# Row maxima in a decoder kernel: their transfer issued by ScalarE instead of SP

### Which function is being tuned?

```python
scores = jnp.einsum('bhqd,bhkd->bhqk', q, k) / math.sqrt(DK)
scores = jnp.where(mask == 0, jnp.float32(-1000000000.0), scores)
probs = jax.nn.softmax(scores, axis=-1)
x = jnp.einsum('bhqk,bhkd->bhqd', probs, v)
x = x.transpose(0, 2, 1, 3).reshape(query.shape[0], query.shape[1], D)
return x @ Wo.T + bo
```

### Which lines change?

SP no longer sends the maxima. Right behind its copy ScalarE waits for that copy's semaphore, in the first three steps also for the filling of the query rows, and issues the same transfer on its own queue. `send_max` and its two calls are gone; buffers and semaphores are the same.

```diff
-            def send_max(n, half):
-
-                sp.wait_ge(mT_ready, 2 * n + half + 1)
-                sp.dma_start(stackQ[MAX_ROW:ALL_ROWS, n % 3, half * HH:(half + 1) * HH, :], mT[:, half, :])\
-                    .then_inc(m_loaded[half], 16)
-
...
                 for i in range(lo - 2, hi):
-                    if lo <= i:
-                        send_max(i, 1)
                     if i + 2 < hi:
                         send_parts(i + 2)
-                    if lo <= i + 1 < hi:
-                        send_max(i + 1, 0)
...
                 act.activation(mT[:, half, :], psA.bitcast(BF16)[0:NPART * HH, 0:S], ACT.Copy)\
                     .then_inc(mT_ready, 1)
+                act.wait_ge(mT_ready, 2 * n + half + 1)
+                if n < 3:
+                    act.wait_ge(q_rows_ready, n + 1)
+                act.dma_start(stackQ[MAX_ROW:ALL_ROWS, n % 3, half * HH:(half + 1) * HH, :], mT[:, half, :])\
+                    .then_inc(m_loaded[half], 16)
```

### What does the profiler show before the change?

The page is one execution under the profiler, slowest core; times in us unless marked ns, Lnnn a source line. Parts: engine busy times, 40 slices in busy tenths (PEclk is TensorE's granted clock), DMA queues, the critical chain, the costliest instruction groups (busy, mean ns, idle before and its releaser), DMA issues.

```text
span 807.4 us, 16423 instructions
## 1 busy us (share of the span) xinstructions
PE 619.4 (77%) x6031; PEld 467.9 (58%) x6032; DVE 524.6 (65%) x1767; ACT 334.0 (41%) x712; POOL 208.3 (26%) x250
## 2 busy tenths in 40 slices
PE   4789989999999575578688603679999997347993
PEld 2567756666555363467687602457766654235992
DVE  3656898998986268876544123776799972574544
ACT  2155656666777232123232201245666664002440
POOL 5111111222221223045435076511111101015421
PEclk9999999999999696769888955898999998556997
DMA  4833443333333000035645414433333312001310
GB/s 124 193 89 94 114 111 81 80 82 80 82 81 95 26 1 26 1 82 150 181 117 134 109 42 114 105 84 80 81 82 81 82 28 79 1 4 49 99 35 26
DMA packets 66609, 64.76 MB, mean 80 GB/s; under 512 B 7977, under 2 KB 60898, under 8 KB 63650
## 3 DMA queue, kind: packets, MB, share of 16 engines
q1 hardware_dynamic: 63602, 57.68, 27.5%
q0 software_dynamic: 2928, 6.04, 3.7%
HBM read 51.14 MB, written 12.06 MB: 78 GB/s over the span
## 4 chain that ended last, share of the span: by engine, by line
PE 41%; DVE 21%; DMA 12%; issue 12%; POOL 7%; ACT 3%; SPq 3%; POOLq 0%; DVEq 0%; ACTq 0%
PE ps L649 5%; DMA slot_rows<-x_dram,tok 5%; PE ps L670 5%; PE ps L627 5%; DVE ps L1284 3%; DMA stackK<-k_parts_dram 3%; DMA stackQ<-mT 3%; PE ps L953 2%; PE ps L652 2%; PE ps L841 2%; POOL slot_rows L1870 2%; PE ps L682 2%; PE ps L631 2%; PE ps L927 2%; POOL arena L1885 2%
## 5 line engine op out<-in xcount | busy, mean ns | idle before, releaser
L1070 ACT ACTIVATE arena<-ps 128x512 f32<-128x512 f32 (+1 forms) x320 | 172.7, 553 | 81.5 <-PE ps L652 33.9
L649 PE MATMUL ps<-stackQ,stackK 76*128 76x256 bf16 (+1 forms) x640 | 142.4, 268 | 14.8 <-DMA stackQ<-mT 14.0
L627 PE MATMUL ps<-stackK,stackQ 73*128 73x256 bf16 (+1 forms) x640 | 128.9, 274 | 14.0 <-DMA stackK<-k_parts_dram 14.0
L1288 DVE TENSOR_REDUCE mx<-ps 128x2 f32<-128x256 f32 (+1 forms) x192 | 110.4, 596 | 43.3 <-PE ps L631 27.5
L1284 DVE CUSTOM_DVE_ANT_0 ps<-ps,given 128x256 f32<-128x256 f32 x256 | 101.1, 451 | 6.1 <-PE ps L627 6.0
L649 PEld LDWEIGHTS ps<-stackQ,stackK 76*128 76x128 bf16 x640 | 59.9, 99 | 67.6 <-issue 24.4
L670 PE MATMUL ps<-arena,v_aug 128*32 128x256 f32 (+1 forms) x1280 | 94.8, 370 | 1.9 <-ACT arena L1070 1.0
L1856 POOL TENSOR_TENSOR rstd<-var_eps,neg_half 128x2 f32<-128x2 f32 x36 | 25.6, 710 | 220.4 <-DVE var_eps L1377 166.5
L627 PEld LDWEIGHTS ps<-stackK,stackQ 73*128 73x128 bf16 x640 | 64.3, 103 | 22.1 <-DMA stackK<-k_parts_dram 14.8
L1870 POOL DMA_INDIRECT slot_rows<-x_dram,tok x40 | 49.1, 1227 | 79.6 <-DVE tok L1528 69.5
L652 PE MATMUL ps<-givenT,ident_b 128*128 128x256 bf16 x256 | 63.7, 274 | 0.0
(11 more groups left out here) (287 smaller groups left out, 1200.0 us busy)
## 6 DMA issues: line engine op xcount, KB each, us to landing
stackQ<-q_parts_dram SPq DMA_DIRECT2D x60, 192.0 KB
stackK<-k_parts_dram SPq DMA_DIRECT2D x20, 576.0 KB
wg_b<-in_L_ffn_wg SPq DMA_DIRECT2D x16, 256.0 KB, 3.7
wu_b<-in_L_ffn_wu SPq DMA_DIRECT2D x16, 256.0 KB, 4.2
wd_b<-in_L_ffn_wd SPq DMA_DIRECT2D x16, 256.0 KB, 4.6
q_parts_dram<-q_parts SPq DMA_DIRECT2D x60, 64.0 KB
k_parts_dram<-k_parts SPq DMA_DIRECT2D x20, 192.0 KB
slot_y_dram<-y_rows SPq DMA_DIRECT2D x32, 80.0 KB, 2.5
```

What stands on the lines that cost most here:

```text
L627: mm = pe.matmul(dst, stackQ[0:KEY_ROWS, buf, h, qb * P:(qb + 1) * P], stackK[0:KEY_ROWS, buf, h, 0:kw], start=True, stop=kind in (KEYS, G ...
L649: mm = pe.matmul(dst, stackK[:, buf, h, kb * P:(kb + 1) * P], stackQ[:, buf, h, q0:S], start=True, stop=kind == KEYS)
L1070: act.activation(probsT[:, unit % 3, i:i + 2, q0:S], psE[:, at % 3, :].rearrange("p (h q) -> p h q", h=2)[:, :, q0:S], ACT.Exp, scale=SCAL ...
L1288: mm = dve.tensor_reduce(mx[:, qb, h:h + 2], psM[:, at % 3, :].rearrange("p (h k) -> p h k", h=2)[:, :, 0:kw], AX, ALU.max, negate=True)
```

### What were the times without the change?

| | |
|---|---|
| time, median of 3 | 809.66 us (806.19 to 820.7) |
| time of the profiled execution | 809.11 us |
| its span | 807.4 us |
| mean granted TensorE clock | 0.866 |
| TensorE matmul busy | 619.4 us (77%) |
| VectorE busy | 524.6 us (65%) |
| ScalarE busy | 334.0 us (41%) |
| GpSimd busy | 208.3 us (26%) |
| chain that ended last, steps on the transfer of the maxima | 3% |

### Faster or slower?

Run time went up by 3.0%.

The changed kernel takes 831.72 us against 814.0 us (median of four runs each); the ratio is 1.0304, 95% interval 1.0235 to 1.0373. The ratios in this document use fast runs alone, and two of the four runs before (818.33 and 820.7 us) were slow ones, so this ratio compares with 806.19 and 809.66 us. Against the 13 later runs of the kernel before (median 811.86 us) the changed kernel's median is 2.4% more. It is slower, and outside the range given. The span of the profiled execution grows from 807.4 to 830.4 us.

A forecast was written before the change was run, and what follows sets the result against it. Attention steps were taken as bound by TensorE and VectorE in lockstep, not by this transfer. 809.7 us, less 6 us of TensorE's waits, plus 8 us for ScalarE's issues, gave about 812 us, range 799 to 826 us.

The forecast's parts named there:

- SP's freedom is a gain: In SP's queue: SP can take up the next step without waiting for ScalarE; counted among the gains, without its own size.
- The gain of 6 us from a queue of its own: TensorE's waits for the maxima: landings perhaps 1.5 us earlier, 6 of 14.0 us gained, mostly where segments fill or drain.
- ScalarE's hold, 0.4 us per step, 8 us in all: ScalarE's 40 issues at 742 ns: mostly absorbed behind half 0, about 0.4 us per step lost behind half 1, 8 us.

### Why was the prediction wrong?

**The outcome and its main cause.** The forecast was 812 us, range 799 to 826; the kernel took 831.7 us, 3.0% more than before (2.4% more than the median of 13 later runs of the kernel before). The main cause is that SP's waits for the maxima had also kept its bulk loads back. Without them SP issues the nine weight loads of the first mixture (256 KB each) from 239.6 us on, a step and a half ahead of the last maxima; before, they began at 254.9 us, behind them. They fill the transfer engines (244 GB/s), TensorE waits 3.3 us for a transfer of 12 KB, and then its granted clock is 0.50 from 248.5 to 268 us. Attention runs in 20 steps, and the maxima of each step go out in two halves; from half 0 of step 10 to half 1 of step 11 the trace grows by 11.3 us, about half of the 23.0 us by which the span grew. One wait in SP ahead of those weights brings that stretch back to +0.2 us, and the weights issued early in the kernel before, with nothing moved to ScalarE, lose 14.6 us there by themselves. The whole times move less clearly: that one wait took the median from 831.7 to 827.3 us, and with all bulk loads held it was 822.9 us. The weights of the second mixture do the same on a smaller scale. They are issued from 655.6 us on instead of 663.1 us, TensorE waits 2.0 us for the maxima, and step 18 is 1.9 us longer; with these loads held it is as long as before.

**The step that failed: that SP's freedom is a gain.** The prediction saw that SP could go on without waiting for ScalarE, counted it on the side of the gains, and did not ask what SP does next. At the end of a segment it is a bulk load whose data nobody needs yet. This is the whole of the largest loss and was no term of the sum.

**The gain of 6 us from a queue of its own.** It did not come. TensorE's waits for the maxima were 16.7 us instead of 14.0, and with all of SP's bulk loads held back still 13.1 us. Two kernels that send the maxima by SP as before show 16.4 and 16.7 us, so such sums differ by some 3 us between traces, and a gain smaller than that is neither shown nor excluded. The separate queue takes the transfer out of the line behind the four loads of the next step, but its bytes share the transfer engines with whatever else runs. With a DMA share of 1.00 between 241 and 248.5 us the transfer issued at 241.64 us released TensorE only at 248.54 us. The Trainium skill, "DMA: Bandwidth & Descriptors", section "Issuing engines are not separate DMA queues", says that transfers started by different engines run on the same 16 DMA engines and interleave, so that a second issuer saves only issue time. This trace agrees that they are shared: the transfer took 6.9 us on a queue that carried nothing else.

**The price of a stall.** No term was given to the clock. Around the wait of 3.3 us the kernel lost 11.3 us, because TensorE came back at half clock. The kernel before has a milder case: a wait of 2.9 us until 118.2 us, then 0.69 of the clock from 119.5 to 125 us. The Trainium skill, "TensorE: Matmul & The Clock Gate", section "HAM oscillation — how this bites in real kernels", describes matmuls that wait for a transfer and go on at the lower clock. The trace agrees: 0.99, the wait, then 0.50.

**ScalarE's hold, 0.4 us per step, 8 us in all.** This step came out as forecast. (The stretch from 219 to 237 us that it was read from lies in the third attention of layer 0, not in a third layer.) The issue holds ScalarE for 729 ns against 742 ns on SP. Steps 5 to 8 and 14 to 17, which no bulk load disturbs, grow by 0.33 to 0.57 us, 0.41 us on average, and with such a hold added to the kernel before six of these eight grow by the same to within 0.03 us (the other two by 1.67 and 0.68 us instead of 0.39 and 0.40). That kernel's whole time rises by a factor of 1.0102 (1.0051 to 1.0152), which is 8.3 us of 814.18. The loss also came by the path named: the exponential behind half 1's copy, then the query part, then VectorE, whose wait for that part goes from 0.25 to 0.62 us. A second transfer that held ScalarE for only 296 ns changed neither five-step stretch by more than 0.3 us, so it is the length of the hold and not the added transfer. Half 0 costs nothing that shows, and gains nothing either: with half 1 given back to SP and half 0 left to ScalarE the steps are as long as before and the ratio is 1.0037 (0.9988 to 1.0086).

**What stays open.** From step 3 to 5 the changed kernel loses 3.6 us, where the kernels that leave SP's order there as it was lose 1.2 to 1.9 us. Holding back the constants that SP loads around step 3 moved the loss from step 3 to step 4 and left 2.9 us, so the early constants are not shown to be the cause of the whole of it. With all bulk loads held the ratio is 1.0188 (1.0107 to 1.0269), with ScalarE's hold alone 1.0102 (1.0051 to 1.0152). The intervals overlap, and whether anything lies between them was not settled.

### What carries over to other kernels?

Before a wait is taken from a queue of issues, read what the queue does next: a wait for a small urgent transfer may be all that keeps megabytes of prefetch from running beside it, and a queue of its own does not protect it. Give the prefetch its own wait when the old one goes. An issue on a computing engine is charged where that engine's work is dense (here about 0.4 us of its 0.73 us) and may cost nothing elsewhere, so judge such a change place by place. Here no place paid: the best version, with only half 0 moved, is as fast as the kernel before and no faster.

### What did the runs show of the hardware that was not expected?

The time that an issue holds ScalarE depends on the transfer's destination: the same 24 x 256 bf16 took 729 ns to three SBUF partitions and 296 ns to DRAM (medians of 40 issues). And a wait of TensorE of 3.3 us was followed by 19.5 us at the 1.2 GHz level in which TensorE was busy for 19.46 us, so that the stretch lost more than three times the wait's length.
